# Graph attention and mixture of experts on 8 cores: blocks of 3, 3, 4, 4, 2 graphs and a reordered head

**Profile.** The page is one execution under the profiler, slowest core; times in us unless marked ns, Lnnn a source line. Parts: engine busy times, 40 slices in busy tenths (PEclk is TensorE's granted clock), DMA queues, the critical chain, the costliest instruction groups (busy, mean ns, idle before and its releaser), DMA issues.

```text
span 144.2 us, 3092 instructions; the slowest of 8 cores (143.4 to 144.2 us)
## 1 busy us (share of the span) xinstructions
PE 136.6 (95%) x1007; PEld 128.5 (89%) x1007; DVE 98.2 (68%) x435; ACT 86.0 (60%) x179; POOL 44.4 (31%) x77
## 2 busy tenths in 40 slices
PE   5999968999999999999999999999999999999991
PEld 5878747999999999998799998988998999999990
DVE  1237979999987899959797969527549434824242
ACT  2349699857998369856989173649454243053530
POOL 6304289591960447232203343021122000000000
PEclk9999999999999999999999999999999999999998
DMA  3866990000001000001000000002000000020001
GB/s 96 226 192 168 259 264 9 0 2 5 0 0 30 14 0 0 0 5 45 11 0 7 0 0 0 0 0 68 12 0 0 0 5 0 12 61 0 5 0 55
DMA packets 8919, 5.58 MB, mean 39 GB/s; under 512 B 948, under 2 KB 8392, under 8 KB 8904
## 3 DMA queue, kind: packets, MB, share of 16 engines
q1 hardware_dynamic: 8752, 5.33, 13.7%
q10 hardware_dynamic: 152, 0.07, 0.2%
HBM read 4.34 MB, written 1.05 MB: 37 GB/s over the span
## 4 chain that ended last, share of the span: by engine, by line
PE 83%; ACT 6%; DVE 4%; DMA 2%; issue 2%; POOL 0%; DVEq 0%; ACTq 0%
PE y_bank L842 39%; PE hid_bank L874 11%; PE hid_bank L880 10%; PE hid_bank L875 10%; PE bank_b L884 2%; PE bank_b L972 2%; DMA a_rows<-L_gnn_a_dram 2%; PE bank_a L984 2%; PE bank_c L960 2%; ACT prob L531 1%; PE bank_a L884 1%; DVE acc L616 1%; ACT L480 1%; ACT L531 1%; PE hid_bank L891 1%
## 5 line engine op out<-in xcount | busy, mean ns | idle before, releaser
L480 ACT ACTIVATE hid<-hid_bank,b_sb 128x384 f32<-128x384 f32 (+2 forms) x80 | 45.3, 603 | 36.6 <-PE hid_bank L880 33.8
L842 PE MATMUL y_bank<-W_sb,hid 128*128 128x128 f32 x504 | 61.6, 276 | 0.1
L842 PEld LDWEIGHTS y_bank<-W_sb,hid 128*128 128x128 f32 x504 | 59.8, 192 | 1.0 <-issue 0.2
L616 DVE SCALAR_TENSOR_TENSOR acc<-y_bank,gate,acc 128x128 f32<-128x128 f32 x126 | 36.0, 343 | 16.9 <-PE y_bank L842 16.7
L874 PE MATMUL hid_bank<-xn_hi,W_lo 128*128 128x384 f32 (+2 forms) x80 | 30.4, 381 | 0.5 <-ACT hid L480 0.5
L875 PE MATMUL hid_bank<-xn_hi,W_hi 128*128 128x384 f32 (+2 forms) x80 | 27.9, 349 | 0.0
L880 PE MATMUL hid_bank<-xn_lo,W_hi 128*128 128x384 f32 (+2 forms) x80 | 27.1, 349 | 0.0
L874 PEld LDWEIGHTS hid_bank<-xn_hi,W_lo 128*128 128x128 f32 x80 | 15.1, 189 | 2.1 <-ACT hid L480 0.9
L880 PEld LDWEIGHTS hid_bank<-xn_lo,W_hi 128*128 128x128 f32 x80 | 14.9, 188 | 1.4
L875 PEld LDWEIGHTS hid_bank<-xn_hi,W_hi 128*128 128x128 f32 x80 | 15.2, 190 | 1.0
L891 PE MATMUL hid_bank<-ident 128*128 128x128 f32 x84 | 12.7, 296 | 1.6 <-POOL ident L348 1.6
(11 more groups left out here) (135 smaller groups left out, 165.8 us busy)
## 6 DMA issues: line engine op xcount, KB each, us to landing
W_sb<-L_ffn_W_dram SPq DMA_DIRECT2D x4, 256.0 KB, 6.0
x_in<-x_dram SPq DMA_DIRECT2D x2, 256.0 KB, 7.3
adj_in<-adj_dram SPq DMA_DIRECT2D x2, 256.0 KB, 5.8
out_dram<-acc SPq DMA_DIRECT2D x2, 256.0 KB, 3.1
x_in<-x_dram SPq DMA_DIRECT2D x2, 192.0 KB, 4.6
adj_in<-adj_dram SPq DMA_DIRECT2D x2, 192.0 KB, 5.0
out_dram<-acc SPq DMA_DIRECT2D x2, 192.0 KB, 2.1
x_in<-x_dram SPq DMA_DIRECT2D x1, 128.0 KB, 3.1
```

The lines of the kernel that those rows point to most:

```text
L480: a.activation(hid[e % NH][:, h, 0:tokens], hid_bank[m % NHB][:, 0:tokens], ACT.Gelu, bias=b1_sb[:, m:m + 1]).then_inc(act[m], 1)
L616: ins = v.scalar_tensor_tensor(acc[q][:, j, :], y[:, j * D:(j + 1) * D], gate[q][:, j, e:e + 1], acc[q][:, j, :], ALU.mult, ALU.add)
L842: ins = t.matmul(y[:, j * D:(j + 1) * D], hid[e % NH][:, h, cols], W2_sb[:, e * HH + h, :], start=(h == 0), stop=(h == HH - 1))
```

**Timings so far.**

| | before |
|---|---|
| median of 3 runs | 145.99 us (145.57 to 146.22) |
| profiled execution, its own time | 145.89 us |
| span of its slowest core (core 3) | 144.2 us |
| spans of the 8 cores | 143.4 to 144.2 us |
| busy in the span: PE, DVE, ACT, POOL | 136.6, 98.2, 86.0, 44.4 us |
| PE busy, 10 to 15, 15 to 20, 20 to 25 us | 4.30, 4.01, 4.26 us |
| DVE busy, the same stretches | 3.21, 4.29, 4.25 us |
| ACT busy, the same stretches | 4.77, 3.94, 4.97 us |
| PE busy, 25 to 30, 30 to 35, 35 to 40 us | 4.83, 5.00, 5.00 us |
| PE busy from 40 to 130 us | 89.93 us |
| granted clock, every stretch up to 140 us | 1.00 |

**Task.**

```python
def _L0_gnn_ref(h, adj, W, a, gamma, beta):
    Wh = jnp.matmul(h, W)
    s1 = jnp.einsum('bnf,f->bn', Wh, a1)        # a1, a2: the halves of a
    s2 = jnp.einsum('bnf,f->bn', Wh, a2)
    e = s1[:, :, None] + s2[:, None, :]
    e = jnp.where(e > 0, e, ALPHA * e)
    e = jnp.where(adj > 0, e, NEG)
    attention = jax.nn.softmax(e, axis=2)
    h_prime = jnp.matmul(attention, Wh)
    mu = jnp.mean(h_prime, axis=-1, keepdims=True)
    var = jnp.mean(jnp.square(h_prime - mu), axis=-1, keepdims=True)
    hn = (h_prime - mu) / jnp.sqrt(var + EPS) * gamma + beta
    return jax.nn.gelu(hn, approximate=False)

def _L0_ffn_ref(x, gamma, beta, Wr, br, W1, b1, W2, b2):
    ...
    xn = (x - mu) * jax.lax.rsqrt(var + EPS) * gamma + beta
    logits = jnp.einsum('bsd,de->bse', xn, Wr) + br
    top_vals, top_idx = jax.lax.top_k(logits, K)          # K = 2 of E = 8
    ...
    for e in range(E):
        h = jax.nn.gelu(jnp.einsum('bsd,dh->bsh', xn, W1[e]) + b1[e], approximate=False)
        y_e = jnp.einsum('bsh,hd->bsd', h, W2[e]) + b2[e]
        y = y + y_e * w_full[..., e, None]
    return y

x = x + _L0_gnn_ref(_layernorm(x, axis=-1), adj, ...)     # graphs of 128 nodes, 128 features
x = x + _L0_ffn_ref(_layernorm(x, axis=-1), ...)          # hidden size 256
```

**Modification.** The blocks have 3, 3, 4, 4 and 2 graphs. VectorE makes the parts 0 and 1 of `W1_hi` (`split_high` with its copy), ahead of `project.0`, and also the parts 0 and 1 of `W1_lo` there, which stood behind `ffn_norm.0`; ScalarE makes part 2 ahead of `affine.0` and part 3 behind `up.0.3`. On ScalarE `mix.1` moves ahead of `scores.1`, and on TensorE `project.1` moves behind `up.0.0`. Several semaphores count graphs where they counted blocks (`a_own`, `a_prob`, `f_norm`), so that the next engine starts at the first graph. The centred W gets a matmul and a wait of its own, behind the ones that lead to the scores. The second norm's reciprocal root takes its epsilon from a record of the statistics and a factor on gamma, and so one GpSimd operation where there were two. The x of block 2 is loaded behind W1, its adj ahead of W2. There are more `warm` transposes, and the order of the stages is another on all four engines.

```diff
-BLOCKS = (2, 3, 4, 4, 3)
+BLOCKS = (3, 3, 4, 4, 2)
...
     "PE": """
         warm.0 warm.0 warm.0 warm.0 warm.0 warm.0 warm.0 warm.0 warm.0 warm.0 turn_W.0 node_scores.0
-        warm.0 warm.0 W_a.0 warm.0 warm.0 warm.0 mix.0 warm.0 warm.0 scores.0 node_scores.1 gnn_rows.0
+        centre_W.0 W_a.0 warm.0 warm.0 mix.0 warm.0 warm.0 warm.0 scores.0 node_scores.1 warm.0 warm.0
...
-        warm.0 warm.0 warm.0 logits.0 turn_rows.0 warm.0 warm.0 warm.0 project.1 warm.0 warm.0 up.0.0
-        up.0.1 up.0.2 down.0.0 gatesT.0 up.0.3 bias_term.0 down.0.1 up.0.4 down.0.2 up.0.5 up.0.6
...
+        turn_rows.0 warm.0 warm.0 warm.0 warm.0 warm.0 logits.0 up.0.0 project.1 up.0.1 up.0.2 up.0.3
+        down.0.0 gatesT.0 down.0.1 bias_term.0 up.0.4 up.0.5 up.0.6 down.0.2 down.0.3 scores.2
...
     "ACT": """
-        turn_W.0 node_scores.0 W_a.0 scores.0 softmax.0 mix.0 probT.0 node_scores.1 gnn_rows.0
-        split_W1_hi.0 split_W1_hi.1 affine.0 scores.1 split_W1_hi.2 softmax.1 ffn_norm.0 probT.1 mix.1
-        turn_rows.0 split_W1_hi.3 up.0.0 up.0.1 up.0.2 gatesT.0 affine.1 up.0.3 up.0.4 up.0.5 up.0.6
...
+        turn_W.0 node_scores.0 W_a.0 scores.0 softmax.0 mix.0 probT.0 gnn_rows.0 node_scores.1
+        split_W1_hi.2 affine.0 mix.1 scores.1 softmax.1 ffn_norm.0 turn_rows.0 probT.1 up.0.0 up.0.1
+        up.0.2 up.0.3 split_W1_hi.3 affine.1 gatesT.0 up.0.4 up.0.5 up.0.6 ffn_norm.1 up.0.7 softmax.2
...
     "DVE": """
-        norm_stats.0 mask.0 node_scores.0 scores.0 probT.0 norm_stats.1 project.0 affine.0 node_scores.1
-        mask.1 ffn_stats.0 scores.1 ffn_norm.0 split_W1_lo.0 split_W1_lo.1 probT.1 norm_stats.2 logits.0
...
+        norm_stats.0 mask.0 node_scores.0 scores.0 norm_stats.1 split_W1_hi.0 probT.0 split_W1_hi.1
+        split_W1_lo.0 split_W1_lo.1 project.0 affine.0 mask.1 node_scores.1 ffn_stats.0 scores.1
+        ffn_norm.0 mask.2 norm_stats.2 probT.1 logits.0 project.1 gates.0 affine.1 norm_stats.3
...
+        def split_high(copy, eng, part):
+            rows = slice(part * (E // W1_PARTS), (part + 1) * (E // W1_PARTS))
+
+            eng.wait_ge(W1_loaded[part], 16)
+            copy(W1_hi[:, rows, :], W1_sb[:, rows, :]).then_inc(W1_hi_ready[part], 1)
+
...
+            load_x(EARLY_BLOCKS)
...
+            load_adj(EARLY_BLOCKS)
             sp.dma_start(W2_sb[:, :, :], W2.rearrange("e (a p) d -> p (e a) d", p=128)).then_inc(W2_loaded, 16)
...
                 if stage == "split_W1_lo":
                     if b == 2:
 
-                        pool.wait_ge(f_norm, 1)
+                        pool.wait_ge(f_norm, BLOCKS[0])
                     split_low(g, pool, b)
...
-                    g.tensor_scalar(rstd_f[q][:, 0:n], mv_f[q][:, 0:n, 1], 1.0 + EPS, EPS * EPS,
-                                    ALU.mult, ALU.add).then_inc(f_eps, 1)
-                    pool.wait_ge(f_eps, b + 1)
-                    g.tensor_tensor(rstd_f[q][:, 0:n], rstd_f[q][:, 0:n], half_power[:, 0:n],
-                                    ALU.pow).then_inc(f_rstd, 1)
+                    need(pool, f_norm, before(b - 1))
+                    inverse_root(rstd_f[q], mv_f[q], n, f_rstd)
...
                     for j in range(n):
-                        ins = a.activation(mask[q][:, j, :], mask[q][:, j, :], ACT.Identity, bias=s12[q][:, 0, j:j + 1])
-                    ins.then_inc(a_own, 1)
+                        a.activation(mask[q][:, j, :], mask[q][:, j, :], ACT.Identity,
+                                     bias=s12[q][:, 0, j:j + 1]).then_inc(a_own, 1)
...
-                    t.matmul(hid_bank[0][:, D:2 * D], W_sb[:, :], centre[:, :], start=True, stop=True)
-                    t.matmul(hid_bank[0][:, 2 * D:3 * D], centre[:, :], W_sb[:, :], start=True, stop=True).then_inc(W_turned, 1)
+                    t.matmul(hid_bank[0][:, D:2 * D], W_sb[:, :], centre[:, :], start=True, stop=True).then_inc(W_turned, 1)
+                if stage == "centre_W":
+
+                    pe.wait_ge(w_loaded, 32)
+                    pe.wait_ge(centre_ready, 1)
+                    t.matmul(hid_bank[1][:, 0:D], centre[:, :], W_sb[:, :], start=True, stop=True).then_inc(W_a_done, 1)
...
-                    transposes(bank_b, [prob[q][:, j, :] for j in range(n)]).then_inc(a_probT, 1)
+                    transposes(bank_b, [prob[q][:, j, :] for j in range(n)], (a_prob, before(b))).then_inc(a_probT, 1)
```

More of the change, by code:

```diff
@@ L47 @@
         warm.0 warm.0 warm.0 warm.0 warm.0 warm.0 warm.0 warm.0 warm.0 warm.0 turn_W.0 node_scores.0
-        warm.0 warm.0 W_a.0 warm.0 warm.0 warm.0 mix.0 warm.0 warm.0 scores.0 node_scores.1 gnn_rows.0
+        centre_W.0 W_a.0 warm.0 warm.0 mix.0 warm.0 warm.0 warm.0 scores.0 node_scores.1 warm.0 warm.0
         warm.0 warm.0 warm.0 warm.0 warm.0 warm.0 warm.0 warm.0 warm.0 warm.0 warm.0 warm.0 warm.0
-        probT.0 warm.0 warm.0 warm.0 warm.0 project.0 mix.1 warm.0 warm.0 warm.0 warm.0 warm.0 warm.0
@@ L51 @@
-        warm.0 warm.0 warm.0 warm.0 warm.0 warm.0 warm.0 scores.1 warm.0 warm.0 warm.0 warm.0 warm.0
+        warm.0 warm.0 warm.0 warm.0 warm.0 probT.0 gnn_rows.0 warm.0 warm.0 warm.0 warm.0 project.0
+        mix.1 warm.0 warm.0 warm.0 warm.0 warm.0 warm.0 warm.0 warm.0 warm.0 warm.0 warm.0 warm.0 warm.0
+        warm.0 warm.0 warm.0 warm.0 warm.0 warm.0 warm.0 warm.0 warm.0 scores.1 warm.0 warm.0 warm.0
         warm.0 warm.0 warm.0 warm.0 warm.0 warm.0 warm.0 warm.0 warm.0 warm.0 warm.0 warm.0 warm.0
-        warm.0 warm.0 warm.0 warm.0 warm.0 ffn_norm.0 warm.0 warm.0 warm.0 warm.0 warm.0 probT.1 warm.0
@@ L54 @@
-        warm.0 warm.0 warm.0 logits.0 turn_rows.0 warm.0 warm.0 warm.0 project.1 warm.0 warm.0 up.0.0
-        up.0.1 up.0.2 down.0.0 gatesT.0 up.0.3 bias_term.0 down.0.1 up.0.4 down.0.2 up.0.5 up.0.6
-        down.0.3 up.0.7 scores.2 ffn_norm.1 down.0.4 down.0.5 logits.1 up.1.0 down.0.6 down.0.7 probT.2
-        up.1.1 down.1.0 mix.2 gatesT.1 up.1.2 up.1.3 bias_term.1 project.2 down.1.1 up.1.4 up.1.5
-        scores.3 down.1.2 up.1.6 up.1.7 down.1.3 down.1.4 probT.3 down.1.5 down.1.6 ffn_norm.2 mix.3
@@ L59 @@
[L59 to L63, removed]
@@ L64 @@
-        down.4.2 down.4.3 up.4.4 up.4.5 down.4.4 up.4.6 down.4.5 up.4.7 down.4.6 down.4.7
+        warm.0 warm.0 warm.0 warm.0 warm.0 warm.0 warm.0 warm.0 warm.0 warm.0 ffn_norm.0 warm.0 probT.1
+        turn_rows.0 warm.0 warm.0 warm.0 warm.0 warm.0 logits.0 up.0.0 project.1 up.0.1 up.0.2 up.0.3
+        down.0.0 gatesT.0 down.0.1 bias_term.0 up.0.4 up.0.5 up.0.6 down.0.2 down.0.3 scores.2
+        ffn_norm.1 up.0.7 down.0.4 logits.1 up.1.0 down.0.5 probT.2 down.0.6 up.1.1 down.0.7 mix.2
+        down.1.0 gatesT.1 project.2 bias_term.1 up.1.2 up.1.3 down.1.1 scores.3 up.1.4 up.1.5 down.1.2
@@ new lines @@
+        up.1.6 down.1.3 down.1.4 up.1.7 probT.3 down.1.5 ffn_norm.2 down.1.6 down.1.7 logits.2 mix.3
+        up.2.0 project.3 up.2.1 up.2.2 gatesT.2 down.2.0 up.2.3 scores.4 bias_term.2 up.2.4 up.2.5
+        down.2.1 probT.4 down.2.2 ffn_norm.3 up.2.6 down.2.3 down.2.4 up.2.7 mix.4 logits.3 down.2.5
+        up.3.0 project.4 down.2.6 gatesT.3 up.3.1 up.3.2 down.2.7 up.3.3 up.3.4 bias_term.3 down.3.0
+        down.3.1 ffn_norm.4 up.3.5 up.3.6 down.3.2 logits.4 down.3.3 up.3.7 down.3.4 up.4.0 down.3.5
@@ new lines @@
+        split_W1_hi.2 affine.0 mix.1 scores.1 softmax.1 ffn_norm.0 turn_rows.0 probT.1 up.0.0 up.0.1
+        up.0.2 up.0.3 split_W1_hi.3 affine.1 gatesT.0 up.0.4 up.0.5 up.0.6 ffn_norm.1 up.0.7 softmax.2
+        up.1.0 probT.2 up.1.1 mix.2 gatesT.1 up.1.2 up.1.3 up.1.4 up.1.5 affine.2 up.1.6 softmax.3
+        up.1.7 probT.3 ffn_norm.2 mix.3 up.2.0 up.2.1 up.2.2 affine.3 gatesT.2 up.2.3 up.2.4 softmax.4
+        up.2.5 up.2.6 probT.4 ffn_norm.3 mix.4 up.2.7 up.3.0 up.3.1 gatesT.3 affine.4 up.3.2 up.3.3
@@ L75 @@
+        up.3.4 up.3.5 ffn_norm.4 up.3.6 up.3.7 up.4.0 gatesT.4 up.4.1 up.4.2 up.4.3 up.4.4 up.4.5 up.4.6
+        up.4.7
     """,
     "DVE": """
-        norm_stats.0 mask.0 node_scores.0 scores.0 probT.0 norm_stats.1 project.0 affine.0 node_scores.1
-        mask.1 ffn_stats.0 scores.1 ffn_norm.0 split_W1_lo.0 split_W1_lo.1 probT.1 norm_stats.2 logits.0
-        project.1 gates.0 affine.1 norm_stats.3 bias_term.0 down.0.0 down.0.1 ffn_stats.1 down.0.2
-        node_scores.2 ffn_norm.1 mask.2 down.0.3 scores.2 down.0.4 down.0.5 mask.3 norm_stats.4 down.0.6
@@ L81 @@
[L81 to L85, removed]
@@ new lines @@
+        scores.2 down.0.3 logits.1 down.0.4 mask.3 down.0.5 gates.1 down.0.6 node_scores.3 down.0.7
+        probT.2 project.2 bias_term.1 down.1.0 affine.2 down.1.1 scores.3 down.1.2 ffn_stats.2 down.1.3
+        ffn_norm.2 down.1.4 down.1.5 down.1.6 mask.4 node_scores.4 probT.3 logits.2 down.1.7 gates.2
+        project.3 affine.3 scores.4 ffn_stats.3 bias_term.2 down.2.0 ffn_norm.3 down.2.1 down.2.2
+        down.2.3 probT.4 down.2.4 logits.3 down.2.5 gates.3 project.4 affine.4 down.2.6 down.2.7
@@ L88 @@
```

(76 more changed lines are left out.)

33 lines of the change are left out of this document (14 added, 19 removed).

**Outcome.** Run time went down by 1.0%.

The kernel with the change took 144.82 us (median of 7 runs, 144.02 to 145.40), the kernel before 146.01 us (7 runs, 145.57 to 147.19). The ratio is 0.9896 with a 95% interval of 0.9854 to 0.9939, so it is faster by 1.2 us.

What follows compares the result with a forecast made beforehand. TensorE, nearly gapless from 25.18 us, sets the end: its start plus the work left. First gelu 0.3 us later, work 1.5 us less, 0.1 us less behind the last matmul: about 1.2 us less, 144.8 us, range 143.8 to 146.0.

Steps and rivals of the forecast that it cites:

- The step on the work left: TensorE from its start to the last matmul: one graph moves into the head, 0.5 us more done early; 1.5 us less.
- The step on the head: Before the first gelu: a third graph delays block 1's scores 1.6 us, ScalarE gives time back; gelu 0.3 us later.
- The way to the other side: In the head: VectorE's casts and W_lo end late, delaying project.0; first expert 2.3 us later, 146.8 us; slower overall 0.15.
- The statement that warming brings nothing: TensorE's clock: already full before the change, so warming was said to bring nothing; no gain in us was counted.

**Why the prediction was right, and where it was not.**

The forecast was 144.8 us and the time 144.82 us. The direction and the main mechanism were right: a graph leaves the stretch that TensorE sets. The number is that close by luck: the work left fell by 0.85 us more than forecast, and the slowest core lost 1.1 us against the others, which the forecast did not have. (Its own terms, 0.3 later, 1.5 and 0.1 less, add up to 1.3 us less, or 144.7 us, where it wrote 1.2.) On the slowest cores, 144.2 us of span before and 143.1 us after, block 0's scores start 1.34 us later, the way from there to the first gelu is 0.21 us longer, the one from there to the last addition 2.36 us shorter, and the rest 0.26 us shorter.

**The main cause** of the 1.2 us is less work in the stretch in which TensorE sets the time. From the first gelu to the last addition a core took 116.65 us before and 114.3 us after, on every core: 2.35 us less. The block sizes alone, in the old order with the clock kept full, gave 115.33 us, so 1.3 us come from the graph that left this stretch for the head. The new order gives another 1.0 us; 0.7 us of it are two waits of TensorE, for an addition of VectorE and for a gelu, which the kernel with the sizes alone has and the changed one has not. The rest of it was not isolated.

**The step on the work left** said 1.5 us less, and 0.1 us less behind the last matmul: mis-sized, it was 2.35 us to the last addition, and from the last matmul's start to the end 3.4 us before and 2.9 us after. By TensorE's time per kind, attention work fell by 0.88 us (0.66 forecast), the second norm's transposes and logits by 0.62 us (0.30 forecast). The graph itself was priced nearly right: with the sizes alone they fell by 0.68 and 0.40 us, and the rest came with the new order. The 0.5 us for three wide halves done ahead of the first gelu did not come, as TensorE had only two done by then; project.1, 0.59 us, fell into the stretch, where it filled a gap of 0.47 us, as forecast. What the step lacked altogether is up, 1.3 us less for the same matmuls. That gap is 0.47 us of it; the other 0.8 us lie in no wait that the trace of the kernel before names, and stay open.

**The step on the head** said that the first gelu comes 0.3 us later. As the median of the cores it came 0.37 us later (24.39 to 24.76 us). That it fits is luck as well. The forecast had block 1's scores 1.6 us later (its two terms, 0.8 and 0.9 us, make 1.7) and 1.3 us given back by ScalarE. In fact neg_max, VectorE's last operation on these scores, came 2.7 us later as a median, 0.5 us of it since the work on block 0's scores began later. Between neg_max and the first gelu lay 7.0 us before and 4.7 us after: the scaled copy mixT (0.89 us) and a cast (0.63 us) are gone, as forecast, and the exp's table load of 1.28 us now runs ahead of the scores, which nobody had counted. The Trainium skill, page "ScalarE: Activation LUTs", section "What ACT_TABLE_LOAD costs", gives about 1283 ns for the load; every one of the rows shown is 1.28 us. That the load is hidden is read from the traces; no run put it back behind the scores by itself.

**The head is what makes the sizes pay.** The sizes alone, with enough warm transposes, made the kernel 2.6 us slower than before (148.61 us), since the head grew by 3.4 us from block 0's scores to the first gelu. The reordered head gives all of it back. Moving two casts of W1 back to ScalarE and VectorE's subtractions behind the second norm cost 0.85 us, half of it since GpSimd's subtraction then ran beside VectorE's and took 2.59 us for 1.39. And the new order with the old sizes took 147.69 us: TensorE then waited 1.4 us for the gates of the short first block. Neither part is a gain alone (148.61 and 147.69 us, against 146.0 before).

**The way to the other side** that the prediction named, casts and subtractions that end late and hold back project.0, did not happen: VectorE waited 0.56 us for project.0 behind them on the slowest core. The two casts took 0.4 us each, not 0.5.

**What was missed** is the slowest core. The cores' spans fell by 2.2 us as a median but by 1.1 us on the slowest. The first load of x is 192 KB and not 128, and the load of the attention vector `a`, 1 KB, lands later: its first matmul started at 3.76 to 4.13 us before and 3.85 to 4.62 us after, and with 128 KB put back at 3.76 to 3.88 us. TensorE stands idle meanwhile, and on the slowest core, where it did so for 0.65 us, the six matmuls of the first mix took 1.64 us and not 0.91. Two other cores had 1.23 and 1.24 us, one of them with no idle time, so what holds the pace back is not settled. Three more warm transposes ahead of the use of that load brought them to 0.91 us on all cores and the kernel to 143.69 us (ratio to before 0.9843, 0.9826 to 0.9859, where the change alone has 0.9896, 0.9854 to 0.9939). The late load itself they can't mend, and the spans still spread over 1.9 us.

**The statement that warming brings nothing** since the clock was full did not hold at that place: the kernel with the three transposes more took about 0.8 us less. How much of that they give is not firm, as one run without them took 143.46 us; in it the load of `a` was used by 4.43 us on every core, and no first mix took over 1.10 us. For the waits of the rest of the head the statement was not refuted: that run had 19 warm transposes fewer there, and a full clock. But four more runs of the same kernel had two cores at a granted clock of 0.85 and took over 161 us, which stays unexplained. And with the sizes alone and the old counts the granted clock fell to 0.50 for some 7 us on five cores, which cost 2.2 us (150.84 us, against 148.61 us with 39 warm transposes more).

**What to carry to other kernels.**

Where one engine sets the time from some moment on, move work in front of that moment, but measure the head and the stretch behind it separately: here the sizes took 1.3 us off one and put 3.4 us on the other, and only a reordered head made that a gain. The time is the slowest core's: compare the spans of all cores, and when they spread, look for the first stretch in which they part; here a larger first load delayed a 1 KB load on which TensorE waits. When a wait gets longer, the warm work in it has to be counted anew.

**What was not expected of the hardware.**

- In the kernels before and after, the granted clock in the records reads 1.00 from the start, yet the first transposes start 0.21 us apart, twice the 0.107 us of later ones, and mix.0 took 1.64 or 0.91 us at the same granted clock of 1.00. For the first 9 us the pace has to be read from the durations.
- A granted clock of 0.50 followed a stretch (21 to 24 us, core 1, the sizes alone) in which TensorE was busy for 1.1 of 3 us, with gaps of 1.40 and 0.70 us. Core 5 of the same run kept 1.00 with gaps of 1.39 and 0.70 us, and gaps of 1.36 us in the kernel with fewer warm transposes left it at 1.00.
- GpSimd's 128x512 subtraction takes 1.27 to 1.40 us with no subtraction of VectorE beside it and 2.59 us beside VectorE's (2.25 us in the kernel before).
- With a first x load of 192 KB the wait for a load of 1 KB on another queue grew by up to 0.5 us.
